# One row group per half pass, three staging tiles, later shared pieces and 81 casts in a mixture-of-experts layer

### What is the reference?

```python
# attention, then (this is where the change acts) a routed and a shared feed-forward block
x = layernorm(x + attention(x))
logits = x @ router_w
expert_idx = argmax(logits, -1); score = sigmoid(max(logits, -1))
xs = x * score[:, None]
for e in range(8):                      # each token goes through one expert
    m = (expert_idx == e)[:, None]
    xe = where(m, xs, 0)
    h = silu(xe @ gate_w[e]) * (xe @ up_w[e])
    out = out + where(m, h @ down_w[e], 0)
shared = silu(x @ shared_gate_w) * (x @ shared_up_w) @ shared_down_w
x = layernorm(x + out + shared)         # D = F = 2048
```

### Which lines change?

Four things. The first four shared blocks' rows go as one group per half pass over passes 1 to 8 (before: two per half pass over passes 1 to 4), through three `hsx` tiles with a semaphore each. TensorE reads the window registers six at a time between the last eight pairs of transposes. Shared piece 45 moves from between the halves of pass 15 to behind it, so that 45, 46 and 47 stand at the end. 81 chunks of `ed` are cast ahead instead of 70, the eleven more being issued in the fill stage. Beside these, the `y_s` stores are counted by two semaphores (`m // 6`) instead of three (`m // 4`).

```diff
@@ -24,7 +24,8 @@
-PCK = [()] * 16 + [tuple(range(16))] + [tuple(range(1, 16, 2))] * 5 + [tuple(range(1, 15, 2))] * 2
+PCK = ([()] * 16 + [tuple(range(16))] + [(0, 2, 4, 6, 8, 10, 12, 14, 15)] * 4
+       + [(0, 2, 4, 6, 8, 10, 11, 13, 14, 15)] * 2 + [(0, 2, 4, 6, 8, 10, 12, 14, 15)])
 PCL = [(j, k) for j in range(24) for k in PCK[j]]
@@ -198,7 +199,7 @@
     hgx = [at(f"hgx{i}", (197 + i) * K, 512) for i in range(2)]
-    hsx = at("hsx", 199 * K, 512)
+    hsx = [at(f"hsx{i}", (199 * K, 204 * K + 64, 205 * K + 64)[i], 512) for i in range(3)]
     yst = [at(f"yst{i}", (188 + i) * K, 512) for i in range(12)]
@@ -280,14 +281,14 @@
     s_hq = [sem(f"s_hq{i}") for i in range(2)]
-    s_hx = sem("s_hx")
+    s_hx = [sem(f"s_hx{i}") for i in range(3)]
     s_ch = [sem(f"s_ch{i}") for i in range(24)]
...
     s_hl = [sem(f"s_hl{i}") for i in range(2)]
-    s_ys = [sem(f"s_ys{i}") for i in range(3)]
+    s_ys = [sem(f"s_ys{i}") for i in range(2)]
     s_dw = [sem(f"s_dw{i}") for i in range(4)]
@@ -370,15 +371,15 @@
-        return [3 * j, 3 * j + 1] if j < 15 else [45]
+        return [3 * j, 3 * j + 1] if j < 15 else []
...
-        return [3 * j + 2] if j < 15 else [46, 47]
+        return [3 * j + 2] if j < 15 else [45, 46, 47]
...
-        return [4 * (j - 1) + 2 * p, 4 * (j - 1) + 2 * p + 1] if 1 <= j < 5 else []
+        return [2 * (j - 1) + p] if 1 <= j < 9 else []
@@ -606,6 +607,8 @@
+        adr = [t.alloc_register(f"adr{w}", reg_id=ADR0 + w) for w in range(NW)]
+        sta = [t.alloc_register(f"sta{w}", reg_id=STA0 + w) for w in range(NW)]
         for i in range(16):
@@ -625,16 +628,17 @@
             if i >= 8:
-                for g in (2 * (i - 8), 2 * (i - 8) + 1):
-                    wtrans(g, 0)
-                    wtrans(g, 1)
-
-
-        t.wait_ge(dv_srt, SRT_A + 11)
-        adr = [t.alloc_register(f"adr{w}", reg_id=ADR0 + w) for w in range(NW)]
-        sta = [t.alloc_register(f"sta{w}", reg_id=STA0 + w) for w in range(NW)]
-        t.load(adr, woff[0:1, 0:NW])
-        t.load(sta, woff[0:1, NW:2 * NW])
+                u = i - 8
+                wtrans(2 * u, 0)
+                wtrans(2 * u, 1)
+                if u == 0:
+                    t.wait_ge(dv_srt, SRT_A + 11)
+                lo, hi = 3 * u, min(3 * u + 3, NW)
+                t.load(adr[lo:hi], woff[0:1, lo:hi])
+                t.load(sta[lo:hi], woff[0:1, NW + lo:NW + hi])
+                wtrans(2 * u + 1, 0)
+                wtrans(2 * u + 1, 1)
+
@@ -671,9 +675,9 @@
             if g4 in (0, 1):
-                t.wait_ge(dv_s, 16 + min(3 * (gq // NG) + 2, 46))
+                t.wait_ge(dv_s, 16 + min(3 * (gq // NG) + 2, 45))
             elif g4 in (3, 4):
-                t.wait_ge(dv_s, 16 + min(3 * (gq // NG) + 3, 47))
+                t.wait_ge(dv_s, 16 + 3 * (gq // NG) + 3)
             if gq >= 2:
@@ -718,12 +722,12 @@
                         t.wait_ge(dv_h, 12 * j + 6 * p - 6 + i // 2 + 1)
-                        if p == 1 and i < 4:
+                        if p == 1 and i < 4 and j < 15:
                             t.wait_ge(dv_s, 16 + 3 * j + 1)
...
                         if i >= 8:
-                            t.wait_ge(dv_s, 16 + NU)
+                            t.wait_ge(dv_s, 16 + NU - 1)
                     else:
@@ -757,8 +761,8 @@
                         htrans(gq)
-                if k in (8, 12) and j < 16:
-                    for g in hq_groups(j, p)[k // 4 - 2:k // 4 - 1]:
+                if k == 8 and j < 16:
+                    for g in hq_groups(j, p):
                         hqtrans(g, gq0 + 3)
@@ -774,22 +778,24 @@
             half(j, 0, xs_ap)
-            t.wait_ge(dv_h, 12 * j + 2)
-            gu(between(j)[0], 0, 1)
             if j < 15:
+                t.wait_ge(dv_h, 12 * j + 2)
+                gu(between(j)[0], 0, 1)
                 if j >= 1:
...
                 if hq_groups(j, 0):
-                    t.wait_ge(ac_hx, hq_groups(j, 0)[1] + 1)
+                    t.wait_ge(ac_hx, hq_groups(j, 0)[0] + 1)
                 gu(between(j)[1], 6, 7)
...
             if hq_groups(j, 1):
-                t.wait_ge(ac_hx, hq_groups(j, 1)[1] + 1)
+                t.wait_ge(ac_hx, hq_groups(j, 1)[0] + 1)
             gu(after(j)[0], 6, 7)
...
                 gu(after(j)[1], 4, 5)
+                t.wait_ge(dv_s, 16 + 46)
+                gu(after(j)[2], 6, 7)
         for j in range(16, 24):
@@ -1138,14 +1144,15 @@
                 emul(j, m)
-            hmul(between(j)[0], 1)
             if j < 15:
+                hmul(between(j)[0], 1)
                 hmul(between(j)[1], 7)
...
                 hmul(after(j)[1], 5)
+                hmul(after(j)[2], 7)
@@ -1288,9 +1295,9 @@
             a.wait_ge(pe_hq, g + 1)
-            if g >= 1:
-                a.wait_ge(s_hx, 16 * g)
-            a.copy(hsx[:, :], pbh[6][:, 0:512]).then_inc(ac_hx, 1)
+            if g >= 3:
+                a.wait_ge(s_hx[g % 3], 16 * (g // 3))
+            a.copy(hsx[g % 3][:, :], pbh[6][:, 0:512]).then_inc(ac_hx, 1)
@@ -1322,8 +1329,8 @@
                 esilu(j, m)
-            ssilu(between(j)[0], 0)
             if j < 15:
+                ssilu(between(j)[0], 0)
                 ssilu(between(j)[1], 6)
@@ -1334,13 +1341,16 @@
                 ssilu(after(j)[1], 4)
+                ssilu(after(j)[2], 6)
         for gq in range(16 * NG - 3, 16 * NG):
...
         a.wait_ge(pe_ht, 16 * NG)
-        a.wait_ge(s_hx, 16 * 16)
+        a.wait_ge(s_hx[0], 16 * 6)
+        a.wait_ge(s_hx[1], 16 * 5)
+        a.wait_ge(s_hx[2], 16 * 5)
         for c in range(3):
@@ -1349,7 +1359,7 @@
                 if j >= 1:
-                    a.wait_ge(s_ys[m // 4], 64 * j)
+                    a.wait_ge(s_ys[m // 6], 96 * j)
                 a.copy(yst[m][:, 0:n], pb[m % 6][:, 0:n]).then_inc(ac_y, 1)
@@ -1512,6 +1522,9 @@
+        for i in range(4):
+            g.wait_ge(pe_fl, i + 1)
+            precast(2)
         for c in range(4):
@@ -1523,6 +1536,9 @@
                 ch_load(4 + w // 2)
+                precast(1)
+            elif w < 10:
+                precast(1)
             elif w >= 10:
@@ -1548,8 +1564,9 @@
                 for w in hq_groups(j, 0):
-                    hq_gather(w + 2)
-            if k == 13:
+                    if w + 2 < 16:
+                        hq_gather(w + 2)
+            if k == 12:
                 for w in hq_groups(j, 1):
@@ -1567,8 +1584,8 @@
             if i == 0:
-                for m in range(3):
-                    g.wait_ge(s_ys[m], 64 * 8)
+                for m in range(2):
+                    g.wait_ge(s_ys[m], 96 * 8)
             g.indirect_dma_start(ygt[i % 2][:, :], None, y_s.ap(),
@@ -1670,7 +1687,7 @@
                                 [[8192, 128], [512, 4], [1, 128]]),
-                        ap(hsx, 512, 0, [[128, 4], [1, 128]])).then_inc(s_hx, 16)
+                        ap(hsx[g % 3], 512, 0, [[128, 4], [1, 128]])).then_inc(s_hx[g % 3], 16)
@@ -1683,6 +1700,7 @@
                 y.wait_ge(pe_ch, 256)
+                y.wait_ge(pe_gu, 2 * (NU - 2))
             elif w4 == 2:
@@ -1735,7 +1753,7 @@
                                 [[2048, 128], [128 * 2048, n], [1, 256]]),
-                        ap(yst[m], 512, 0, [[256, n], [1, 256]])).then_inc(s_ys[m // 4], 16)
+                        ap(yst[m], 512, 0, [[256, n], [1, 256]])).then_inc(s_ys[m // 6], 16)
```

### What does the profiler show before the change?

The page is one execution under the profiler, slowest core; times in us unless marked ns, Lnnn a source line. Parts: engine busy times, 40 slices in busy tenths (PEclk is TensorE's granted clock), DMA queues, the critical chain, the costliest instruction groups (busy, mean ns, idle before and its releaser), DMA issues.

```text
span 2702.5 us, 46761 instructions; the slowest of 8 cores (2666.8 to 2702.5 us)
## 1 busy us (share of the span) xinstructions
PE 2482.0 (92%) x16766; PEld 1571.8 (58%) x16766; DVE 722.4 (27%) x1622; ACT 588.2 (22%) x1107; POOL 504.0 (19%) x755
## 2 busy tenths in 40 slices
PE   5999999989999887769779999999998898988997
PEld 2444444434544456547467777777775787875443
DVE  2543677754443111001111111111111000001764
ACT  0010455534442211111111111112111110100211
POOL 1000555420000211221011111111111121201211
PEclk8999999999999998889889999999999999989998
DMA  9979898597895888966789899899987999999652
GB/s 154 173 120 113 131 136 137 104 209 180 194 190 99 183 142 150 161 122 120 127 140 160 159 161 169 159 170 173 169 174 239 235 223 231 223 207 208 232 187 109
DMA packets 158935, 451.01 MB, mean 167 GB/s; under 512 B 24864, under 2 KB 78880, under 8 KB 150560
## 3 DMA queue, kind: packets, MB, share of 16 engines
q0 software_dynamic: 80912, 345.05, 71.9%
q1 hardware_dynamic: 77808, 102.96, 12.5%
HBM read 644.42 MB, written 104.50 MB: 277 GB/s over the span
## 4 chain that ended last, share of the span: by engine, by line
PE 82%; DMA 13%; issue 1%; ACT 1%; DVE 1%; POOL 0%; SPq 0%; DVEq 0%; ACTq 0%; POOLq 0%
PE pb L730 31%; PE pb L702 13%; PE pb L490 8%; PE pb L825 7%; PE pb L533 6%; DMA hs_s<-hsx 5%; PE pb L593 4%; PE pb L424 4%; PE pb L426 4%; DMA y_s<-yst 2%; DMA dw<-sd 2%; DMA xw<-xw 1%; DMA xres<-xt 1%; DMA hs_s<-hsg 1%; PE pbh L680 1%
## 5 line engine op out<-in xcount | busy, mean ns | idle before, releaser
L730 PE MATMUL pb<-ch,xsT 128*128 x5888 | 667.6, 273 | 9.8 <-issue 8.8
L730 PEld LDWEIGHTS pb<-ch,xsT 128*128 x5888 | 572.0, 98 | 82.2 <-issue 10.6
L702 PE MATMUL pb<-xsT,sgw 128*128 128x512 bf16 x1536 | 350.7, 390 | 88.5 <-ACT hsx L1293 64.7
L730 PE MATMUL pb<-ch,hT 128*128 x2944 | 333.9, 276 | 37.1 <-ACT yst L1353 18.9
L730 PEld LDWEIGHTS pb<-ch,hT 128*128 128x128 bf16 x2944 | 289.5, 99 | 81.1 <-issue 42.8
L702 PEld LDWEIGHTS pb<-xsT,sgw 128*128 128x128 bf16 x1536 | 152.3, 100 | 278.1 <-issue 112.0
L1131 DVE SCALAR_TENSOR_TENSOR hb<-pb,scS,sge 128x128 bf16<-128x128 f32 x368 | 98.5, 342 | 712.5 <-ACT sge L1303 712.4
L1482 POOL DMA_DIRECT2D ch<-eg x256 | 137.3, 541 | 502.0 <-PE pb L730 451.4
L490 PE MATMUL pb<-xT,wq 128*128 128x512 bf16 x1024 | 230.8, 379 | 0.0
L533 PE MATMUL pb<-wo,o_t 128*128 128x512 bf16 x992 | 224.0, 382 | 4.9 <-DMA wo<-wo 4.3
L825 PE MATMUL pb<-dw,hsb 128*128 128x512 bf16 x896 | 193.5, 379 | 0.0
(11 more groups left out here) (175 smaller groups left out, 2111.0 us busy)
## 6 DMA issues: line engine op xcount, KB each, us to landing
ch<-eg POOLq DMA_DIRECT2D x256, 512.0 KB, 22.8
pc_s<-ed POOLq DMA_DIRECT2D x70, 512.0 KB, 10.0
ch<-pc_s POOLq DMA_DIRECT2D x70, 512.0 KB, 18.6
ch<-ed POOLq DMA_DIRECT2D x58, 512.0 KB, 18.3
xres<-xt SPq DMA_DIRECT2D x16, 1024.0 KB, 11.2
y_s<-yst SPq DMA_DIRECT2D x88, 128.0 KB, 17.5
he_s<-hst SPq DMA_DIRECT2D x78, 128.0 KB, 9.7
xw<-xw POOLq DMA_DIRECT2D x16, 512.0 KB, 15.2
```

The source lines that it names most:

```text
L702: m = t.matmul(pb[bank][:, :], sgw[(2 * f + m2) % 4][:, dc * 128:(dc + 1) * 128], ap(xsT, 32768, tb * 8192 + dc * 128, [[2048, 4], [1, 128]]),
L730: m = t.matmul(pb[i // 2][:, o:o + 256], lhs(w, k), cols(w, c), start=k == 0 and i % 2 == 0, stop=k == 15, skip_group_check=True)
```

### How long did it take before?

| what | value |
|---|---|
| time, median of 3 runs | 2712.38 us (2710.28 to 2712.61) |
| profiled execution, its own time | 2704.04 us |
| its span, slowest core | 2702.5 us (all cores 2666.8 to 2702.5) |
| PE busy | 2482.0 us, 92% |
| DVE, ACT, POOL busy | 722.4, 588.2, 504.0 us |
| chain by line | PE L730 31%, PE L702 13%, DMA hs_s<-hsx 5%, DMA y_s<-yst 2% |
| ACT sge L1303, one instruction of 128 columns | 391 ns |
| DVE hb L1131, one instruction of 128 columns | 342 ns |
| DMA hs_s<-hsx x16, issue to landing | 2.0 / 17.0 / 27.8 us (min, median, max) |
| DMA ch<-eg x256, issue to landing, median | 22.8 us |

### What was predicted before the run?

TensorE was taken as the bound, with holes made by DMA latency. Terms 95 + 6 + 12 - 3 = 110 us off 2712 gave 2602, stated as 2605 us, range 2585 to 2636.

### What happened to the run time?

Change in run time: -3.7%.

The kernel after the change takes 2606.3 to 2613.1 us, against 2711.33 us before (median of four): the ratio is 0.9629, 95% interval 0.961 to 0.9648, some 100 us less. Runs in which half of the chip or all of it showed a lower clock and a longer time (here two of five, 3017 and 3027 us) are left out of the times and ratios, here and in the experiments.

What follows compares the result with a forecast made beforehand.

Steps and rivals of the forecast that it cites:

- Passes 1 to 4 cost 107 us too much, and 95 come back: Gate/up passes 1 to 4, with four row groups each through one staging tile: 107 us excess, gain 95.
- One group a half pass with three tiles takes the store out of that path: Passes 1 to 8: each hsx store gets one and a half passes to land, so the copy no longer waits for it.
- Eight us are given back to contention: Passes 5 to 8 now carry gathers and 256-byte stores while chunk loads run near capacity: some 8 us given back.
- Reading the registers between transposes gives 6 us: Ahead of pass 0: register reads between transposes hide most of an 8.8 us issue gap, gain 6.
- Eleven more casts ease the down stage a little, and cost nothing in the sum: Down stage: DMA stays at 1.02 of its share, which eleven more casts ease a little; no separate term.
- a way to the other side: Faster passes only wait for chunks instead, and added casts hold back fill-stage gathers: near 2720 us; slower given 0.02.
- Two y counters give 12 us, helped a little by the casts: Down stage: counters split at the half pass ask for older y stores, saving 12 of TensorE's 18.9 us wait.
- Pass 15 loses 3 us: Pass 15 loses the piece that covered its evictions, leaving about 3 us of ScalarE time open: loss 3.

### Why was the prediction right, and where its terms were not?

The forecast was 2605 us; 2606 to 2613 were measured. **The main cause of the outcome** is that the rows of the first shared blocks now go one group per half pass instead of two. With that one edit alone, a single staging tile kept, the kernel took 2616 to 2622 us where the kernel before took 2703 to 2720 on the same chip, and its 16 gate/up passes fell from 1106.6 to 1015.4 us. In the kernel before, ScalarE's second copy of a half pass waited for a store that lands 17 us after issue in the median and 28 at most. It held back the evictions queued behind it, and so TensorE. These are further waits of the kernel before in passes 0 to 5 (us in total, times, longest), and the busy row of those passes and of the undisturbed one behind them (us, the busy times of PE, PEld, DVE, ACT and POOL, PEclk, DMA share, GB/s):

```profile
ACT hsx L1293 <- DMA hs_s<-hsx: 128.3, 6, 28.0
...
PE pb L702 <- DVE hb L1131: 23.1, 3, 14.0
...
PE pbh L691 <- DMA hgx<-hq_s,idx_i: 1.6, 1, 1.6
```

```profile
996.99:1416.41 419.42, 330.08 (x2500) 239.65 (x2500) 40.89 (x131) 65.46 (x177) 60.40 (x100) 0.89 0.81 139
1416.41:1478.78 62.37, 62.34 (x487) 46.60 (x488) 8.19 (x27) 11.36 (x34) 9.54 (x18) 1.00 0.88 152
```

- *Passes 1 to 4 cost 107 us too much, and 95 come back.* The mechanism is right, the size 7 us too high: the passes gave 88 us after the change and 92 with the edits to the rows alone. Reading the loss as the distance between two pass lengths (419.4 us for five passes, against 62.4 us each later) was what made it come out. TensorE's wait for the copy, 64.7 us, would have given a third too little. The rows above close the sum: TensorE also waited 23.1 us for VectorE, whose input came from the evictions behind the copy on ScalarE, and 1.6 for a gather, and it was busy 18.4 us longer than five times 62.34. Of that about 4 us are the transposes, which stay. The rest is matmuls at the lower clock, a part that the prediction did not name: it put all that the copy's wait leaves open down to the evictions.
- *One group a half pass with three tiles takes the store out of that path.* It does, but only one of the two edits does it: the spread alone gave all. Three tiles with two groups per half pass took 2660 to 2667 us, and TensorE then waited 49.3 us for the gathers, three of which landed 35 to 41 us after their issue.
- *Eight us are given back to contention.* With the spread alone passes 0 to 5 took 314.0 us, within 2 us of five times 62.4, and no chunk was waited for. After the whole change they took 318.7, with three waits for chunk loads, 8.3 us, and one later pass of 69.3 us. Why the kernel with all edits waits for chunks is open; with the casts taken out the passes took 1013.4 us, but with the casts in and the three y counters back they took 1013.7 too, on the same chip.
- *Reading the registers between transposes gives 6 us.* Right: 8.8 us of idle time ahead of pass 0 became 1.5, and without the eleven casts the fill stage fell from 156.1 to 149.4 us.
- *Eleven more casts ease the down stage a little, and cost nothing in the sum.* This is a step that failed, and the costliest. Their price in the fill stage was named only as a way to the other side, by way of the gathers, and stands in no term of the sum. Eight of them, issued in the first quarter of that stage, made a 128 KB store to `hq_s` land after 35.3 us, where before the median was 4.7 us and the longest 9.7. VectorE waited 34.8 us for these stores, and the sort came late behind it on the same engine. TensorE waited 12.2 and 5.1 us for the two and was busy 4.5 us longer at a lower granted clock (0.92 instead of 0.96). With the casts taken out the fill stage was 21 us shorter and the down passes 16 us longer, so the casts brought nothing on the whole: 2600 to 2609 us without them.
- *Two y counters give 12 us, helped a little by the casts.* The down stage gave 19, but the cause is wrong and the term came near by luck: with the old three counters the down passes took 347.6 us instead of 344.6, and without the casts they took 360.6 with the new counters in. ScalarE then still waited 96.0 us in four waits for the y stores (core 0), the slowest of which landed 36.7 us after its issue.
- *Pass 15 loses 3 us.* It lost nothing that shows. The prediction's own working, six banks at two times 391 ns against 0.44 us, gives 2 us and not 3. On the slowest core TensorE's matmuls stood open for 1.1 us in all between the halves. But before the change there was as much at this place, 1.1 us behind the piece that was moved, 0.9 of it a wait for VectorE.

The sum was 110 us: 92 in the passes (95 less the 3 of pass 15), 6 in the fill stage and 12 in the down stage. By the medians of the cores the passes gave 88, the fill stage took 14 and the down stage gave 19, together 93. The misses are thus 4 and 20 us on one side and 7 on the other. The times differ by about 100 us and the slowest cores of the two profiled executions by 91; the parts without an edit alone differed by 5 us between these two. That the forecast was within 9 us of every measured time is luck in part, since its terms did not hold one by one.

The DMA queues fit what the Trainium skill says in "DMA: Bandwidth & Descriptors", section "Queues, rings and completion order": each DMA engine takes turns between the queues it has work for, a packet at a time. The trace agrees: from 855 to 877 us after the start the packets of the `hq_s` stores, 1 KB each, left in five turns some 5 us apart. In each turn stood 16 packets of the casts, 32 KB each, that took 4.7 us. Behind the last of them, from 880 us on, the packets left in one stream, and the store that had taken 35.3 us landed at 885.

### What carries over to other kernels?

Count the work that rides along a pass in landings, not in bytes: where a gather or a store takes 20 to 40 us under load, one per half pass of 31 us was hidden with a single staging tile, and two were not, even with three tiles behind the store (and two for the gathers). Read the price of a recurring wait as the difference between a disturbed and an undisturbed pass: here 107 us, of which the wait by its own name was 64.7. When transfers are moved into a stage that looks half idle (DMA share 0.59), ask first which short store of that stage has someone waiting for it.

### What did the runs show of the hardware?

- A store of 128 KB took from 1.7 to 35.3 us from issue to landing, by what the other queue carried: 1.7 in the median of the fill stage without the added casts (core 0), 17.7 to 28.2 beside the chunk loads of the passes, 35.3 beside eight DRAM-to-DRAM casts, whose packets of 32 KB held each engine for 4.7 us between two packets of the store.
- The same gather of rows landed after 16 to 18 us in the median while the passes stood still for the stores, after 26 to 34 us with the groups spread and nothing else changed, and after 34 to 43 us after the whole change. Taking one wait away made the other transfers slower, by half to more than twice.
- With the groups spread alone five passes took 314.0 us, 62.8 us each, at a DMA share of 1.01 and without a wait for a chunk, so a share of one is not yet a bound.
